# Query and output projections in attention issued as pairs of 64-column matmuls

**Profiler page.** How to read it: one execution, slowest core, us unless ns; L and a number is a source line. 1 busy time by engine, 2 the same in 40 slices (tenths; PEclk the granted TensorE clock), 3 DMA queues, 4 the chain that set the end, 5 groups by cost and what they waited for, 6 DMA issues and landing times.

```text
span 1995.3 us, 38657 instructions; the slowest of 8 cores (1983.4 to 1995.3 us)
## 1 busy us (share of the span) xinstructions
PE 1918.0 (96%) x13456; PEld 897.9 (45%) x13456; DVE 1267.6 (64%) x2081; ACT 1098.8 (55%) x1243; POOL 171.1 (9%) x265
## 2 busy tenths in 40 slices
PE   5999899999999999999999999999999999999998
PEld 3544444444444445444444444444444444444443
DVE  5623566666666667666666666666666565768677
ACT  2325789888888873544444444444444362526250
POOL 2001111110000100000010000000101000001010
PEclk8999999999999999999999999999999999999999
DMA  9627633332225427788878767766668587678966
GB/s 238 191 43 125 114 68 73 75 81 50 49 65 92 111 66 229 154 157 156 149 148 150 143 133 134 138 127 127 127 129 135 138 295 236 185 226 250 279 205 223
DMA packets 83178, 290.19 MB, mean 145 GB/s; under 512 B 11056, under 2 KB 11056, under 8 KB 69040
## 3 DMA queue, kind: packets, MB, share of 16 engines
q0 software_dynamic: 22080, 148.91, 41.0%
q1 hardware_dynamic: 60912, 138.81, 21.1%
HBM read 394.64 MB, written 60.82 MB: 228 GB/s over the span
## 4 chain that ended last, share of the span: by engine, by line
PE 90%; DVE 4%; DMA 3%; issue 2%; ACT 0%; DVEq 0%; ACTq 0%; POOLq 0%; SPq 0%
PE PS_B L743 14%; PE PS_C L743 14%; PE PS_A L743 11%; PE PS_D L601 6%; PE PS_B L835 5%; PE PS_C L835 5%; PE PS_D L543 5%; PE PS_D L835 4%; PE PS_A L835 4%; PE PS_D L632 3%; PE PS_D L613 3%; PE PS_B L535 3%; PE PS_A L522 3%; DMA arena<-wq 2%; PE PS_B L582 2%
## 5 line engine op out<-in xcount | busy, mean ns | idle before, releaser
L743 PE MATMUL PS_B<-arena 128*128 128x512 bf16 x1280 | 303.9, 380 | 0.3 <-DVE arena L1225 0.3
L743 PE MATMUL PS_C<-arena 128*128 128x512 bf16 x1280 | 291.9, 379 | 0.0
L989 ACT ACTIVATE arena<-arena 128x1024 bf16<-128x1024 bf16 x160 | 161.4, 1051 | 206.1 <-PE PS_C L835 98.4
L916 ACT ACTIVATE arena<-arena 128x1024 bf16<-128x1024 bf16 x256 | 254.7, 1046 | 0.0
L743 PE MATMUL PS_A<-arena 128*128 128x512 bf16 x1024 | 231.8, 379 | 1.0 <-DVE arena L1255 1.0
L1182 DVE TENSOR_TENSOR arena<-arena 128x1024 bf16<-128x1024 bf16 x320 | 215.5, 682 | 2.2 <-ACT arena L916 2.2
L743 PEld LDWEIGHTS PS_B<-arena 128*128 128x128 bf16 x1280 | 125.5, 98 | 152.2 <-issue 2.1
L743 PEld LDWEIGHTS PS_C<-arena 128*128 128x128 bf16 x1280 | 125.2, 98 | 151.0
L902 ACT ACTIVATE arena<-PS_B 128x1024 bf16<-128x1024 f32 x171 | 174.7, 1021 | 30.5 <-PE PS_B L582 28.0
L902 ACT ACTIVATE arena<-PS_A 128x1024 bf16<-128x1024 f32 x171 | 174.6, 1021 | 29.8 <-PE PS_A L582 26.8
L902 ACT ACTIVATE arena<-PS_C 128x1024 bf16<-128x1024 f32 x170 | 173.7, 1022 | 26.2 <-PE PS_C L582 22.7
(11 more groups left out here) (136 smaller groups left out, 2304.5 us busy)
## 6 DMA issues: line engine op xcount, KB each, us to landing
arena<-dws SPq DMA_DIRECT2D x288, 256.0 KB, 4.8
arena<-gwt POOLq DMA_DIRECT2D x32, 1024.0 KB, 8.8
arena<-uwt POOLq DMA_DIRECT2D x32, 1024.0 KB, 8.8
dws<-dwt POOLq DMA_DIRECT2D x64, 512.0 KB, 10.9
arena<-xt SPq DMA_DIRECT2D x16, 1024.0 KB, 12.3
arena<-wq POOLq DMA_DIRECT2D x32, 512.0 KB, 5.6
arena<-wo POOLq DMA_DIRECT2D x6, 2048.0 KB, 23.7
arena<-xt SPq DMA_DIRECT2D x32, 256.0 KB, 4.4
```

What stands on the lines that cost most here:

```text
L743: m = e.matmul(BK(bank), w[:, c * P:(c + 1) * P], factor_x(j, c), start=(first and c == 0), stop=(c == 7), skip_group_check=not first)
L916: e.activation(v, v, AF.Copy, bias=-128.0, scale=1.0).then_inc(a_cen, 1)
L989: e.activation(dst, RG(ring_of(g, qt)), AF.Copy, bias=c, scale=1.0).then_inc(a_dcen, 1)
```

**Old kernel.**

| What | Value |
|---|---|
| median of 3 runs | 1995.53 us (1992.5 to 1995.69) |
| time of the profiled execution | 1996.89 us |
| span of its slowest core | 1995.3 us (cores 1983.4 to 1995.3) |
| PE busy | 1918.0 us (96%) |
| DVE busy | 1267.6 us (64%) |
| ACT busy | 1098.8 us (55%) |
| chain that ended last | PE 90%, DVE 4%, DMA 3%, issue 2% |
| granted clock in slices 2 to 40 | 0.9 or more |

**Task.**

```python
D_MODEL = 2048; NUM_HEADS = 32; NUM_KV_HEADS = 8; HEAD_DIM = 64
q = (x @ Wq + bq).reshape(B, S, NUM_HEADS, HEAD_DIM).transpose(0, 2, 1, 3)
k = (x @ Wk + bk).reshape(B, S, NUM_KV_HEADS, HEAD_DIM).transpose(0, 2, 1, 3)
v = (x @ Wv + bv).reshape(B, S, NUM_KV_HEADS, HEAD_DIM).transpose(0, 2, 1, 3)
scores = jnp.einsum('bhqd,bhkd->bhqk', q, k) / np.sqrt(HEAD_DIM)
attn = jax.nn.softmax(scores, axis=-1)
ctx = jnp.einsum('bhqk,bhkd->bhqd', attn, v)
return ctx.transpose(0, 2, 1, 3).reshape(B, S, D_MODEL) @ Wo + bo
...
x = x + attention(layernorm(x))
x = x + ffn(layernorm(x))   # down(silu(gate) * up), 8-bit weights with a scale per row
```

**Patch.** Each full matmul of a fill tile (128 rows by 128 columns of weights, 512 moving columns) becomes two, on columns 0 to 63 and 64 to 127 of the weights, with the same moving data, into partitions 0 to 63 and 64 to 127 of the same PSUM bank. That holds for the query projection, its first four tiles ahead of and at the start of the loop included, and for the output projection inside the loop. Order, waits and buffers stay. The output projection behind the loop is not touched.

```diff
@@ queries
                 for c in range(c0, c1):
-                    m = e.matmul(ps, WQ(k)[:, c * P:(c + 1) * P], HT(k // 16, c),
-                                 start=(c == 0), stop=(c == 15))
+                    for r in (0, 64):
+                        m = e.matmul(ps[r:r + 64, :], WQ(k)[:, c * P + r:c * P + r + 64],
+                                     HT(k // 16, c), start=(c == 0), stop=(c == 15))
@@ project
                 for dc in range(c0, c1):
-                    m = e.matmul(FILL_BANK, CTXT(0, dc)[:, tm * P:(tm + 1) * P],
-                                 bfv(WO_KB[n] * KB, II)[:, dc * 512:(dc + 1) * 512],
-                                 start=(dc == 0), stop=(dc == 15))
+                    for r in (0, 64):
+                        m = e.matmul(FILL_BANK[r:r + 64, :],
+                                     CTXT(0, dc)[:, tm * P + r:tm * P + r + 64],
+                                     bfv(WO_KB[n] * KB, II)[:, dc * 512:(dc + 1) * 512],
+                                     start=(dc == 0), stop=(dc == 15))
```

**Outcome.** About level: a run takes 0.35% less time than it did.

The changed kernel took 1987.96 us (median of 10 runs, 1985.97 to 1991.54) against 1996.18 us beside it (median of 10): ratio 0.9965, 95% interval 0.9956 to 0.9973, that is some 7 us (5.4 to 8.8 us) faster.

The account below looks back on a forecast made before the run. The prediction took TensorE to bound the loop where the change acts. From 1995.5 us it took off 15 us for lost changes of shape and added 3 us for longer waits: 1983.5 us, range 1977 to 1992 us.

Parts of the forecast that it names:

- this lost change of shape: Even steps, contexts to fill: the fill takes the contexts' shape, so about 126 steps lose one of three switches, 15 us.
- The pairs run at full rate: Fill pieces: a pair of 64-column matmuls with 512 moving columns takes the same 0.213 us as a full matmul.
- The opposite case: Fill halves overlap only in part; a tenth lost on 150 us gives back 15 us and more, about 1999 us; slower 0.09.
- The price of a switch: TensorE in the loop: each change of array shape costs about 0.12 us, from distances of 0.14, 0.12 and 0.10 us.
- What tile begins give back: Tiles begun in even steps: longer waits for VectorE's copy and wq, some 22 x 0.1 us plus wq loads, 3 us taken.
- the term of 15 us: Even steps with a fill: 126 switches at 0.12 us each come off the path, 15 us.

**Why the prediction was right in kind, and its gain too large.**

Predicted were 1983.5 us in a range of 1977 to 1992 us, 12 us faster; measured were 1987.96 us, ratio 0.9965 (0.9956 to 0.9973), some 7 us faster.

- **Main cause.** The fill piece now has the array shape of the contexts before it, so one of three changes of shape goes in the even steps, and with it its price. In the traces the fill's weights load while the contexts still run: their first load began 0.10 us ahead of the fill's first matmul, where before it stood idle for 0.20 us and began together with it. From contexts to fill the median distance beyond the matmuls' own time fell from 138 to 36 ns. At the 100 places where the piece continues a tile that took 9.3 us off the loop. Halves in the even steps alone gave the whole gain (0.9956 of the time before, 0.9942 to 0.9969). Halves in the odd steps alone, behind the 32-column sums, gave none: the loop from step 31 of its 258 on, where no core's granted clock fell, took 495.2 us instead of 493.8 us, and the one whole time was 1997.48 us beside 1994.76 to 1997.57 us. The prediction counted on this lost change of shape, and it came; of the weight loads it says nothing.
- **The pairs run at full rate.** The prediction took a pair of 64-column matmuls with 512 moving columns at the 0.213 us of a full one. It held: six halves were left after 0.75 us, three full matmuls after 0.76 us. The opposite case, halves with the same moving data that overlap only in part, did not come about.
- **The price of a switch was 0.10 us, not 0.12 us.** The prediction averaged three kinds of changes (0.14, 0.12 and 0.10 us beyond the matmuls' own time) and took a step within one shape to be free. But 36 ns stay between contexts and fill, and most of that is the contexts' own: their first pair behind a switch gives way to the second after 133 ns, where later pairs take 109 ns. These 24 ns belong to the switch into the contexts, which stays. So 126 x 0.102 = 12.9 us instead of 15 us.
- **What tile begins give back came out near the 3 us predicted, in part by luck.** The prediction took 22 x 0.1 us for waits for VectorE's copy and the rest for wq. Of the 126 even steps with a fill, 26 begin a tile, and there the distance stayed the same in sum (21.1 and 21.0 us), which costs 26 x 0.10 = 2.6 us; first pieces in odd steps, whose switches stay, took 0.6 us more. At one of the tiles TensorE waited 1.0 to 7.2 us from core to core (before 1.0 to 6.3 us), for a wq load where it was long; a change there could have moved the sum by more than either term.
- **A cost was left out.** The change also cuts the pieces of the odd steps, which the prediction counted as neutral since their switches stay. They leave the fill 17 ns later (median 111 to 128 ns), and from fill to scores the loop's sum grew by 2.0 us. So the term of 15 us should have been 12.9 - 2.0 = 10.9 us. With the 3.2 us at tile begins that makes 7.7 us; the loop gained 7.3 us (570.6 to 563.3 us).
- **What the other runs add.** Cutting the even steps only should save the odd steps' loss. Over the whole loop no gain shows (563.1 us), since a wait for a wq load was 1.7 us longer and the clock behind it was at half on more cores; from step 31 on the loop took 485.8 us instead of the changed kernel's 487.1 us (493.9 us before), so that most of it is there. Putting the sums ahead of the contexts, so that the odd steps match too, brought the short distance at all 252 places (34 ns) but only 4 us of loop: from step 31 on 10.9 us went at the fill, and 6.0 us came back between the scores and what follows, mostly since contexts began to wait for exponentials. With full matmuls that order did nothing (1.0005, 0.9996 to 1.0014).
- **What stays open.** Some idle time of TensorE has no visible cause: 0.9 us in the mean at one place of the changed kernel, and 6 us more on one core with the sums ahead of the contexts. Nor is it shown why the wait for wq differs so much from core to core.

**What to carry to other kernels.**

Where TensorE alternates between small groups of different array shapes, count the changes of shape in the loop and price them by the distances between starts: here 0.10 us each, about as much as a pair of 256 columns. A full matmul with 512 moving columns could be cut into two halves at no cost in throughput here (0.75 us for six halves, 0.76 us for three full ones), and it pays to cut it only where its neighbour has that shape. Count only the places where no other wait ends behind the saved time: the first pieces of tiles, 26 of 126 here, gave nothing. And look at the engine that comes next: with the odd steps' changes gone too, TensorE began to wait for ScalarE's exponentials, and half of the further gain went. To compare loops that differ by a few us, leave out stretches with long waits and a fallen clock.

**What the hardware showed that was not expected.**

Behind a change of shape the first pair of 64-column matmuls over all 128 rows takes 24 ns longer than the later ones (contexts 133 instead of 109 ns to the next pair; halves behind the 32-column sums 240 instead of 216 ns), where a first full matmul takes 10 ns longer (226 instead of 216 ns). So halves behind another shape come out later than full matmuls do. A weight load of 64 columns is not shorter than one of 128: 109 and 98 ns in the records. The Trainium skill, "TensorEngine Tiling (Array Packing)", Restrictions, says that column tiling disables fast weight load; the two durations do not speak against it, and whether that is what makes the first pair late no run here shows.
